# The weight rests of the routing stage, all on VectorE and placed between the row list batches

### Which function is being tuned?

```python
logits = xt @ Wr + br                          # 3125 x 8
probs = softmax(logits)
top_p, top_idx = top_k(probs, 2)               # two experts for each node
weights = top_p / top_p.sum(axis=-1, keepdims=True)
h = gelu(einsum('end,edh->enh', xe, W1) + b1)  # W1: 8 x 256 x 1024
y = einsum('enh,ehd->end', h, W2) + b2         # W2: 8 x 1024 x 256
```

### Which lines change?

GpSimd's eight subtractions go to VectorE. The two rests each of experts 0 and 1 stay ahead of the logits. Those of experts 2 to 6 come one behind each of the ten row list batches, W1 and W2 in turn. Those of expert 7 come last.

```diff
         @block.gpsimd
-            for e in range(EXP):
-                pool.wait_ge(s_hi2, e + 1)
-                nc.gpsimd.tensor_tensor(k.w2[:, e, 1], raw2[e % 2][:], k.w2[:, e, 0], ALU.subtract).then_inc(s_lo2, 1)
...
         @block.vector
-            low1(0)
-            low1(1)
+            def low2(e):
+                dve.wait_ge(s_hi2, e + 1)
+                nc.vector.tensor_tensor(k.w2[:, e, 1], raw2[e % 2][:], k.w2[:, e, 0], ALU.subtract).then_inc(s_lo2, 1)
+            for e in range(2):
+                low1(e)
+                low2(e)
...
             nc.vector.tensor_tensor(best[:, 2, :], best[:, 1, :], best[:, 0, :], ALU.subtract).then_inc(s_exp_in, 1)
 
-            low1(2)
             dve.wait_ge(s_cols, 1)
...
                 nc.vector.tensor_scalar(by_p, by_p, k.pidx[:, 0:1], None, ALU.mult).then_inc(s_flags, 1)
+                if c % 2 == 0:
+                    low1(2 + c // 2)
+                else:
+                    low2(2 + c // 2)
...
             link(nc.vector.tensor_copy(k.token_i[:], token_f[:]))
 
-            low1(3)
             dve.wait_ge(s_exp, 1)
...
-            for e in range(4, EXP):
-                low1(e)
+            low1(EXP - 1)
+            low2(EXP - 1)
```

### What did one profiled run look like?

The page is one execution under the profiler, slowest core; times in us unless marked ns, Lnnn a source line. Parts: engine busy times, 40 slices in busy tenths (PEclk is TensorE's granted clock), DMA queues, the critical chain, the costliest instruction groups (busy, mean ns, idle before and its releaser), DMA issues. The chain is left out here.

```text
span 1293.7 us, 30374 instructions
## 1 busy us (share of the span) xinstructions
PE 983.0 (76%) x8471; PEld 840.1 (65%) x8472; DVE 837.9 (65%) x1813; ACT 666.6 (52%) x1826; POOL 582.6 (45%) x595
## 2 busy tenths in 40 slices
PE   4638888887777588774799978113999999999950
PEld 3427777776556466553788978002999988999940
DVE  5647876767777577878798873973544444444426
ACT  4537677765767565653566645222544444444410
POOL 2067777777777667775500002315233333333210
PEclk9859999998989888997899985555999999999985
DMA  5445655555556656550000019143111111111127
GB/s 161 136 135 157 163 153 158 157 153 149 151 142 164 177 140 194 162 158 6 2 0 0 0 44 321 65 158 105 39 49 49 49 49 49 49 49 49 33 79 248
DMA packets 76626, 139.15 MB, mean 108 GB/s; under 512 B 14200, under 2 KB 44612, under 8 KB 76392
## 3 DMA queue, kind: packets, MB, share of 16 engines
q0 software_dynamic: 24960, 69.80, 19.7%
q1 hardware_dynamic: 45634, 62.31, 15.4%
q10 hardware_dynamic: 5926, 5.83, 1.4%
HBM read 119.31 MB, written 18.58 MB: 107 GB/s over the span
## 5 line engine op out<-in xcount | busy, mean ns | idle before, releaser
L641 POOL DMA_INDIRECT rows<-table,src_i x384 | 371.0, 966 | 139.3 <-issue 109.7
L953 PE MATMUL ps_sum<-wx,sel 128*128 128x264 f32 x976 | 268.4, 422 | 74.3 <-DVE wx L711 73.9
L953 PEld LDWEIGHTS ps_sum<-wx,sel 128*128 128x128 f32 x976 | 189.0, 204 | 121.0 <-DVE wx L711 90.9
L834 ACT ACTIVATE sel<-iota_n,dst_e 128x128 f32 x488 | 155.7, 392 | 184.0 <-PE ps_sum L953 163.9
L1128 ACT ACTIVATE e_hf<-e_ps_h,e_b 128x256 f32<-128x256 f32 x256 | 100.1, 473 | 170.3 <-PE e_ps_h L1080 170.3
L711 DVE TENSOR_TENSOR wx<-rows,ps_am 128x1024 f32<-128x1024 f32 x122 | 148.5, 1217 | 40.4 <-ACT ps_am L843 37.9
L1090 PE MATMUL e_ps_y<-w,e_hh 128*128 x1024 | 169.4, 273 | 0.0
L1080 PE MATMUL e_ps_h<-e_xh,w 128*128 128x256 bf16 x1024 | 160.2, 274 | 0.5 <-ACT e_hf L1128 0.5
L1731 POOL DMA_INDIRECT slots<-e_y,slot_i x64 | 63.5, 992 | 210.8 <-DVE e_y L1767 201.0
L1158 DVE TENSOR_TENSOR e_hl<-e_hf,e_hh 128x1024 bf16<-128x1024 f32 x64 | 78.4, 1225 | 115.0 <-ACT e_hh L1133 115.0
L1090 PE MATMUL e_ps_y<-w,e_hl 128*128 x512 | 139.6, 273 | 0.0
(11 more groups left out here) (342 smaller groups left out, 1883.6 us busy)
## 6 DMA issues: line engine op xcount, KB each, us to landing
dst_all<-dst_f SPq DMA_DIRECT2D x98, 256.0 KB
r_raw<-in_L_ffn_W_dram SPq DMA_DIRECT2D x16, 1024.0 KB, 7.7
rows<-table,src_i POOLq DMA_INDIRECT x392
tokens<-w SPq DMA_DIRECT2D x5, 640.0 KB, 10.1
out_dram<-acc ACTq DMA_DIRECT2D x24, 128.0 KB
table<-agg SPq DMA_DIRECT2D x4, 660.0 KB, 4.2
acc<-in_x_dram SPq DMA_DIRECT2D x4, 640.0 KB, 9.0
got<-slots SPq DMA_DIRECT2D x2, 1280.0 KB, 15.8
```

The costliest lines, as they stand in the source:

```text
L641: nc.gpsimd.indirect_dma_start(rows[:, slot, j, :], None, k.table, bass.IndirectOffsetOnAxis(ap=k.src_i[:, j, g:g + 1], axis=0)).then_inc( ...
L834: m = nc.scalar.activation(sel[:, i % RING, j, :], k.iota_n[:, bass.ds(b * P, P)], ACT.Abs, scale=-1.0, bias=k.dst_e[:, j, bass.ds(g, 1)])
L953: m = nc.tensor.matmul(ps_sum[i % 2][:], sel[:, s, j, :], wx[:, s, j, :], start=(j == 0), stop=(j == JG - 1))
```

### How fast was the old version?

| | before |
|---|---|
| time, median of 3 runs | 1293.91 us (1290.12 to 1295.8) |
| the profiled execution | 1295.54 us |
| its span | 1293.7 us |
| PE busy | 983.0 us, 76% |
| DVE (VectorE) busy | 837.9 us, 65% |
| ACT (ScalarE) busy | 666.6 us, 52% |
| POOL (GpSimd) busy | 582.6 us, 45% |
| mean granted TensorE clock | 0.883 of full speed |

### What happened to the run time?

Change in run time: -1.0%.

| | before | changed |
|---|---|---|
| time, median | 1294.86 us (1290.12 to 1296.53, 4 runs) | 1280.38 us (1278.23 to 1284.11, 4 runs) |
| ratio to before | 1 | 0.9897, 95% interval 0.9861 to 0.9933 |
| span of the profiled execution | 1293.7 us | 1282.3 us |
| `route`: first VectorE operation to end of last rest | 768.50 to 884.53, 116.0 us | 770.06 to 872.36, 102.3 us |
| first gather of `experts` | 885.50 us | 873.28 us |

The change makes the kernel faster, by about 1%, and the whole gain lies in `route`: counted from its first operation to the first gather it takes 103.2 us instead of 117.0. That is 13.8 us less. The graph stage ended 1.56 us later in this execution and the part behind the first gather took 0.8 us more; these two account for the profiled spans being only 11.4 us apart.

A forecast was written before the change was run, and what follows sets the result against it. The prediction took VectorE alone to set the end of routing, at about 872.8 us instead of 884.5; 1293.9 less 11.7 gave 1282.2 us, between 1277 and 1288 us 8 times in 10.

The forecast's parts named there:

- Three stalls of VectorE vanish, 11.2 us.: In routing, three VectorE operations overlapped by GpSimd subtractions lose their stalls: 12.4 us less some 1.2, so 11.2 us.
- The rest of expert 2 goes from ahead of the ranks: In routing, ahead of the ranks: nothing gained, since VectorE probably waits about as long for the counts from TensorE.
- Ten rests among the row list batches add 22.9 us.: In routing, ten rests of 2.29 us add 22.9 us to lists and tail of 24.2 us, ending at 867.5.
- The loads of the next weights keep up.: In routing, weights land 5.2 us after a rest, plus 1.90 for the cast, with about 17 us available.
- VectorE alone sets the end, and the experts keep their length.: Routing ends at about 872.8 instead of 884.5, 11.7 us earlier; the experts behind it take as long as before.
- The strongest way to a loss: Rests among casts, landing weights and list matmuls take 3.5 us, not 2.29; twelve cost 15 us more, about 1297 us.

### Why was the prediction right?

The main cause of the measured gain (ratio 0.9897, interval 0.9861 to 0.9933) is that GpSimd's subtractions no longer block VectorE while it computes the routing. (A rest is a weight minus its bf16 rounding; GpSimd used to subtract those of W2.) With all rests on VectorE but at their old places the kernel took 1281.83 us, ratio 0.9915; with the W1 rests moved between the row list batches but the W2 rests left on GpSimd it took 1290.05 us, ratio 0.9979. The routing stage, `route`, is 13.7 us shorter with both (102.3 instead of 116.0). The new engine alone gives 11.0 us (105.0), of which 9.3 are there when the row lists start. The new places alone give 3.8 (112.2), a balance of 16.5 us less waiting and holding behind the lists against 11.6 us more holding within them and 1.4 us of a new wait. With the new engine the places give 2.7 us more; in times, the ratios of engine alone and of both (0.9915 and 0.9897) are not apart by more than their intervals.

Point by point:

- *Three stalls of VectorE vanish, 11.2 us.* Three operations took 4.10, 4.23 and 4.07 us while a GpSimd subtraction ran, and take 0.37, 0.37 and 0.19 now, 11.5 us less. The forecast had inferred the cause from starts that agree. It is now shown: seven subtractions of the same form added on GpSimd, with everything else as in the changed kernel, made five VectorE operations on the path 19.06 us longer in sum and `route` 19.1 us. The Trainium skill, page "SBUF — State Buffer", section "Who interferes with whom", says that GpSimd shares a pair of SBUF ports with VectorE as an exclusive lock, which a VectorE instruction with two SBUF inputs, or one in a two-port mode, needs too. By that rule an operation is held for what is left of the subtraction however short it is itself, and the traces agree: a conversion of 8 elements went from 0.17 to 3.92 us. That one has a single input, and whether it ran in such a mode no run here shows by itself. Two rests at the end of the stage were held as well in the kernel before (3.67 and 4.18 us instead of 2.29). The forecast does not count them, and its sum did not need them, since it added the new stage up by itself.
- *The rest of expert 2 goes from ahead of the ranks, but a wait of about the same length for TensorE's counts takes its place, so nothing is gained.* The wait is 1.41 us where 2.20 went, so this gave 0.8 us that the sum did not have. With the 0.3 us of the first point, the row lists start 50.8 us after the stage began, where 51.9 was forecast.
- *Ten rests among the row list batches add 22.9 us.* They were priced at their length of 2.29 us. The next operation starts 2.20 us after the start of a rest (825.04 - 822.84), so that the lists, tail and ten rests took 46.3 us instead of 47.1.
- *The loads of the next weights keep up.* The cast of expert 4's W1 began 5.0 us after the end of the rest that freed its buffer (5.2 forecast), and its result was ready 7.6 us before VectorE came to them. VectorE had no wait for a cast in the lists or behind them; with all rests on VectorE at the old places it had 3.6 us of such waits.
- *VectorE alone sets the end, and the experts keep their length.* From the end of `route` to the first gather it was 0.9 us (1.0 before), and from that gather to the end 409.0 us (408.2 before).
- *The strongest way to a loss: rests among casts, landing weights and matmuls take 3.5 us instead of 2.29.* It did not come: the rest at 839.68, which lies over the cast at 838.64 to 840.54, took 2.27 us.

`route` from its first operation to the last rest was forecast at 104.3 us and took 102.3; the small terms above, 0.3, 0.8 and 0.9 us, make up that difference. The time was forecast at 1282.2 us and came out at 1280.38.

### What carries over to other kernels?

Before work is given to GpSimd because it is idle, look at what VectorE does in the same stretch. Here a GpSimd subtraction of 4.06 us cost VectorE up to 3.9 us on its path, while the same subtraction on VectorE costs 2.20 us, so off-loading it lost time where VectorE was the bottleneck and was free only where VectorE was waiting anyhow. The operations in these timelines that were many times longer than their neighbours of the same shape, and ended just after a GpSimd subtraction did, were such collisions. Freeing buffers earlier brings only what somebody really waited for, less what the work collides with at its new place: here 2.7 to 3.8 us.

### What did the runs show of the hardware that was not expected?

- GpSimd went ahead of VectorE's next operation although VectorE had been running when it came. In the kernel with seven subtractions added, this GpSimd row (timeline, same columns) was released by a cast while a VectorE rest ran from 839.03 to 841.30:

```profile
840.59 4.63 POOL L1470 TENSOR_TENSOR w<-acc,w 128x2048 bf16<-128x2048 f32 x1 [20.15 <-ACT w L1491]
```

  VectorE's next operation started at 841.22 and took 4.68 us instead of 0.82: the subtraction waited for the rest, and then the batch operation waited for the subtraction. So GpSimd's 4.63 us hold a wait of about 0.6, and the blocking works both ways.
- What was blocked was not a matter of size: operations of 8, 25, 50, 200, 320, 640 and 2048 elements per partition were all held until the subtraction's end.
